# A seven-by-seven involution on one core: maps in tap order, an element-wise maximum, and eleven of forty-nine taps on GpSimd

## The chip, the cores and the metric

The kernel runs on one core of one Trainium2 chip. The metric is the device time of one execution in microseconds. Engines are named as in the profile: PE (TensorE), ACT (ScalarE), DVE (VectorE), POOL (GpSimd), SP (SyncE, which only issues DMAs here).

## What is computed

Three layers follow each other: an involution on a (4, 256, 56, 56) map, an attention layer on 256 channels, and a routed feed-forward layer. Only the involution is touched. Its core, with K = 7, 32 local groups and 8 shared channels a group:

```python
sub2 = x1[:, :, None] - unfold_patches(x2)          # 49 taps, 32 channels, plus 2 position channels
y = relu(bn_eval(feat, ...));  y = conv1x1(y, cw1)  # feat: (n, 34, 49, h*w)
y = relu(bn_eval(y, ...));     wgt = conv1x1(y, cw2, cb2)
wgt = softmax(wgt, axis=2)                          # over the 49 taps
for i in range(K):
    for j in range(K):
        patch = x3p[:, :, i:i + h, j:j + w].reshape(n, LOC, SHARE, h, w)
        out = out + patch * wgt[:, :, idx][:, :, None]
```

## The kernel before, in words

The involution has two parts. `project_stage` normalises x, makes x1, x2 and x3 with 1x1 convolutions and writes them to DRAM. `conv_stage` (from line 369) makes the weights and the weighted sum. Its partitions are 4 images x 32 groups. It works on blocks of 4 image rows (RW = 4), 14 blocks in all.

**Slots.** The work is a software pipeline of 15 slots (`slots`, line 432). In a slot every engine does the front half of block a (logits and their maximum) and the back half of block b = a - 1 (exponentials and weighted sum). The first slot has only a front half, the last only a back half, and thirteen have both.

**Front half, the chain.** The 49 taps are 7 tap rows i of 7 taps j. POOL forms z = x1 - x2 for a tap row (L453), 1568 elements a partition. ACT applies the first ReLU in place (L571). Then come two chunks c per tap row, 14 in a block, each of two image rows. PE's `first(c)` multiplies by cw1 in fp32 (L689) and adds the position features in bf16 (L694). ACT's `second(c)` applies the second ReLU out of PSUM into y2 (L578). PE's `second(c)` multiplies by cw2 (L703). ACT's `third(c)` copies the logits from PSUM to lg (L585). One pair of PSUM banks, 0 and 1, serves both layers, so chunk c + 1 starts when chunk c has been copied out. L689 reads y with the tap j as the fastest index, which is 224 elements apart in y1; lg is held as (pixel, tap), with the tap innermost. DVE reduces every tap row over its innermost axis to a maximum (L634), and then seven of these to one (L640). y1 has two buffers, so POOL's z for tap row i waits until both chunks of tap row i - 2 have gone through `first`:

```python
if not (a.early(1) and i < 2):
    pool.wait_ge(mm1, 2 * (q - 1))
```

**Back half.** POOL subtracts the maximum from the logits (`shift`, L463) and ACT takes the exponential (`expo`, L545). Of the taps, the first 40 go in 20 pairs to DVE: ACT copies a pair of weights to PSUM bank 2 or 3 (`weights`, L558), DVE multiplies them with the window (L654, 3584 elements), ACT copies the weights beside the products as denominators (L565), and PE adds the pair into PSUM banks 4 to 7 with identity matmuls (`add`, L711). The last OWN = 9 taps are POOL's: product (L480) and the denominator's copy (L481), into two buffers, own_a and the output buffer osb; PE adds them too. `own(k)` of POOL, for k of 2 and more, waits until PE has added own(k - 2). At the end DVE takes the reciprocal (L621) and multiplies (L625), and SP stores the block (L504).

**The written-out order.** A slot is a loop over ticks u, one per pair. `CH_AT` puts chunk c into tick c + 1. On PE a tick is: first(c), first tap of pair u, second(c), second tap of pair u, own tap if there is one. The own taps take the last ticks (`OWN_AT`, 11 to 19 before). `MAX_AT` and `FOLD_AT` place DVE's maxima, `EXP_NEXT` and `EXP_NOW` the exponentials, `FIRST_AT` the first ReLUs on ACT. POOL follows one list, in which z 5 stands ahead of own 0 and 1, and z 6 ahead of own 2:

```python
POOL_ORDER = [("z", 0), ("z", 1), ("shift", 2), ("shift", 3), ("z", 2), ("shift", 4), ("shift", 5), ("z", 3), ("shift", 6),
              ("z", 4), ("z", 5), ("own", 0), ("own", 1), ("z", 6)] + [("own", k) for k in range(2, OWN - 1)]
```

After the list come shift(a, 0), shift(a, 1) and the last own tap. Every engine's queue is in order: a wait holds up all that is behind it.

SP loads the planes window (L516) and the position features (L532). ACT issues sixteen small loads of constants before its first slot (L610 to L613).

Of the kernel before, what the change touches and what calls it, by code (L numbers as in the profile page):

```python
# [39 lines left out]
def project_stage(nc, x, par32, parp, proj_w, posw, posh, cw1pT, group_avg, planes, x2_dram, a1_dram, pf_dram, keep):  # L40

    ctx = ExitStack()
    with ctx:
# [54 lines left out]
        pf_out = sem("pf_out")  # L98
        cwp_out = sem("cwp_out")
# [10 lines left out]
        def _(sp):  # L110
            def position_features():

                sp.wait_ge(parts, NPARTS)
                for f in range(3):
                    for c in range(2):
                        sp.dma_start(pf_dram[2 * f + c].rearrange("i h x -> h i x"),
                                     fparts[c * H:(c + 1) * H, f]).then_inc(pf_out, 16)

                for w in range(3):
                    for f in range(3):  # L120
                        sp.dma_start(cw1p18[w * 6 + f * 2:w * 6 + f * 2 + 2, :], cwparts[:, w, :]).then_inc(cwp_out, 16)
# [25 lines left out]
            sp.wait_ge(pf_out, 16 * 6)  # L147
            sp.wait_ge(cwp_out, 16 * 9)
# [53 lines left out]
        def _(v):  # L202
# [21 lines left out]
            by_pixel = [pq[:, k, :].rearrange("p (j w) -> p w j", w=W) for k in range(2)]  # L224
            v.tensor_tensor(ud[:].rearrange("p (w j) -> p w j", j=K7), by_pixel[0], by_pixel[1], ALU.subtract).then_inc(pstep, 1)
# [97 lines left out]
OWN = 9  # L323
# [45 lines left out]
def conv_stage(nc, planes, x2_dram, a1_dram, pf_dram, cw1_bd, cw2_bd, ident_dram, conv_dram, keep):  # L369
    ctx = ExitStack()  # L370
    with ctx:
# [9 lines left out]
        lg = sb("lg", [P, K7, PW, K7])  # L381
# [42 lines left out]
        passed = sem("passed")  # L424

# [16 lines left out]
        def _(pool):  # L442
# [99 lines left out]
        def _(act):  # L542
# [10 lines left out]
            def weights(b, p):  # L553
# [4 lines left out]
                act.activation(ps[:, 2 + p % 2, 0:n * PW].rearrange("p (n h w) -> p n h w", h=RW, w=W), tap_pair(p),  # L558
                               ACT.Copy).then_inc(w_out, 1)

            def denominators(b, p):
# [3 lines left out]
                act.activation(prod[p % 2][:, 0:n, :, SHARE], tap_pair(p), ACT.Copy).then_inc(den_in, 1)  # L565

            def slot(a, b):
# [5 lines left out]
                def second(c):  # L573
                    g = a.g(c)
                    act.wait_ge(mm1, g + 1)
                    if not (a.early(1) and c < 1):
                        act.wait_ge(mm2, g)
                    act.activation(y2[:], ps[:, 0:2, 0:CW], ACT.Relu, scale=s2c[:], bias=u2c[:]).then_inc(relu2, 1)  # L578

                def third(c):  # L580
                    act.wait_ge(mm2, a.g(c) + 1)
                    i, h = c // 2, c % 2 * 2
                    if b and c % 2 == 0:
                        act.wait_ge(shifted, b.q(i) + 1)
                    act.activation(lg[:, i, h * W:(h + 2) * W].rearrange("p (h w) j -> p h (w j)", w=W), ps[:, 0:2, 0:CW],  # L585
                                   ACT.Identity, bias=par[:, CB2:CB2 + 1]).then_inc(logit, 1)

                for u in range(NPAIR_D):
# [18 lines left out]

            for g in range(B):
                q = slice(32 * g, 32 * g + 32)
                act.dma_start(cw1[q, :], cw1_bd[q, q]).then_inc(w_in, 16)  # L610
                act.dma_start(cw2[q, :], cw2_bd[q, q]).then_inc(w_in, 16)
                act.dma_start(ident[q, :], ident_dram[q, q]).then_inc(w_in, 16)
# [4 lines left out]
        def _(v):  # L617
# [11 lines left out]
            def slot(a, b):  # L629
                def rowmax(i):  # L630
                    v.wait_ge(logit, a.g(2 * i + 2))
                    if i == 0 and b and not b.early(1):
                        v.wait_ge(divided, 2 * b.n)
                    v.tensor_reduce(run[:, :, i], lg[:, i], AX.X, ALU.max).then_inc(ranmax, 1)  # L634

                def fold():
                    v.wait_ge(ranmax, K7 * (a.n + 1))
                    if b:
                        v.wait_ge(shifted, K7 * a.n)
                    v.tensor_reduce(mx[:], run[:], AX.X, ALU.max).then_inc(maxed, 1)  # L640

                def pair(p):
# [6 lines left out]
                    w = ps[:, 2 + p % 2, 0:n * PW].rearrange("p (n h w) -> p n h w", h=RW, w=W).unsqueeze(3).broadcast_to([P, n, RW, SHARE, W])  # L649
# [3 lines left out]
                    o = prod[p % 2][:, 0:n, :, 0:SHARE]  # L653
# [17 lines left out]
        def _(pe):  # L671
# [5 lines left out]
            def slot(a, b):  # L677
                def first(c):
# [4 lines left out]
                    if not (a.early(1) and c < 1):  # L683
                        await_ge(logit, a.g(c))
                    y, f = y1[a.qpar(i)], pf[a.qpar(i)]
                    for q in range(2):
                        for r in range(B):
                            h, at = 2 * hh + q, 64 * q + 32 * (r % 2)
                            pe.matmul(ps[at:at + 32, r // 2, 0:CW].rearrange("p (w j) -> p w j", j=K7), diag(cw1, r),  # L689
                                      y[32 * r:32 * r + 32, :, h * W:(h + 1) * W].rearrange("p j w -> p w j"), start=True, stop=False)  # L690
                    for q in range(2):
                        for r in range(B):
                            h, at = 2 * hh + q, 64 * q + 32 * (r % 2)
                            mm = pe.matmul(ps[at:at + 32, r // 2, 0:CW], cwp[32 * r:32 * r + 18, :], f[32 * r:32 * r + 18, h, :],  # L694
# [20 lines left out]
                def pair(p, k):  # L715
# [3 lines left out]
                    mm = add(prod[p % 2][:, k], p == 0 and k == 0, False)  # L719
# [3 lines left out]
                def own(k):  # L723
                    await_ge(own_ready, 2 * (OWN * b.n + k + 1))
# [6 lines left out]
                for u in range(NPAIR_D):  # L731
# [13 lines left out]
            pe.wait_ge(w_in, 16 * 4 * B)  # L745
# [1481 lines left out]
```

## Time and profile before

| what | value |
|---|---|
| median of the runs shown | 3922.48 us (3919.37 to 3923.53, 3 runs) |
| the profiled execution's own time | 3920.62 us |
| its span | 3918.8 us |
| PE, DVE, ACT, POOL busy | 83%, 65%, 52%, 47% |
| involution, first slot | PE starts at 193.4 us |
| involution, last store issued | about 1775 us |
| granted TensorE clock, mean | 0.917 |

Times in the trace are microseconds from the span's start. "Busy" counts each engine's own instructions; a timeline row gives start, duration, engine, line, operation, tiles and count, and in brackets the idle time before it and what ended that. The granted clock is 1.00 at 2.4 GHz and 0.50 at 1.2 GHz.

### The profile page before, as it was taken

The numbers are of one execution on the slowest core, as the hardware profiler recorded it, in microseconds if no ns is written. First come the engines' busy times: TensorE is split into PE (matmuls) and PEld (weight loads), VectorE is DVE, ScalarE is ACT, GpSimd is POOL, SyncE is SP. The second block draws the span as 40 slices with busy tenths as digits, with TensorE's granted clock in tenths as the row PEclk, the third lists the DMA queues.
The fourth block names the chain that finished last, engine by engine and source line by source line (L and its number), as shares of the span: only waits on it lengthen the run. The fifth ranks groups of instructions, "written<-read, shape, count | busy, mean of one in ns | idle before, by whom it ended". The sixth has DMA issues, their size and how long they took to land. (4 is left out here: it accounts for less than half of the span.)

```text
span 3918.8 us, 101868 instructions
## 1 busy us (share of the span) xinstructions
PE 3247.8 (83%) x42750; PEld 1559.7 (40%) x42750; DVE 2532.1 (65%) x2271; ACT 2038.2 (52%) x3476; POOL 1827.0 (47%) x948
## 2 busy tenths in 40 slices
PE   4649888888888898865899899989998999379897
PEld 1214343344444443432433343334433342256675
DVE  6218888888888889895645664566556553554411
ACT  1146666655555666632575556556655666352320
POOL 1137888888888888871422042103301240234332
PEclk9859999999999999997999999999999999689998
DMA  5610111111111111102111111110112010335443
GB/s 200 193 47 24 59 58 56 56 52 56 55 49 57 51 40 59 49 12 92 26 26 53 48 26 26 62 55 10 26 62 63 1 26 24 117 127 180 139 150 116
DMA packets 169631, 257.40 MB, mean 66 GB/s; under 512 B 81780, under 2 KB 128796, under 8 KB 166124
## 3 DMA queue, kind: packets, MB, share of 16 engines
q1 hardware_dynamic: 157120, 219.82, 18.6%
q0 software_dynamic: 11392, 31.02, 2.5%
q8 instruction: 359, 5.88, 0.6%
q14 instruction: 76, 0.62, 0.1%
q10 hardware_dynamic: 684, 0.05, 0.0%
HBM read 152.29 MB, written 79.27 MB: 59 GB/s over the span
## 5 line engine op out<-in xcount | busy, mean ns | idle before, releaser
L654 DVE TENSOR_TENSOR prod<-ps,win 128x3584 f32<-128x3584 f32 x280 | 1085.7, 3887 | 180.2 <-PE ps L711 110.6
L711 PE MATMUL ps<-prod,ident 32*32 32x504 f32 x17920 | 1038.7, 630 | 144.9 <-issue 70.1
L997 POOL TENSOR_TENSOR phk<-kv 128x768 f32<-128x768 f32 (+1 forms) x200 | 347.6, 1740 | 1090.7 <-ACT kv L1086 999.3
L711 PEld LDWEIGHTS ps<-prod,ident 32*32 32x32 f32 x17920 | 413.0, 107 | 404.6 <-issue 344.7
L1128 ACT ACTIVATE phq<-ps 128x896 f32<-128x896 f32 x448 | 384.2, 917 | 199.9 <-PE ps L1394 199.1
L463 POOL TENSOR_TENSOR ex<-lg,mx 128x1568 f32<-128x1568 f32 x98 | 426.0, 4373 | 28.0 <-DVE mx L640 27.8
L453 POOL TENSOR_TENSOR y<-a1w,x2w 128x1568 f32<-128x1568 f32 x98 | 320.0, 3275 | 181.0 <-PE ps L694 163.6
L689 PE MATMUL ps<-y,cw1bd 32*32 32x392 f32 x3136 | 332.6, 836 | 59.3 <-DMA cwp<-cw1p 34.0
L578 ACT ACTIVATE y<-ps,u2c,s2c 128x784 f32<-128x784 f32 x196 | 196.8, 1004 | 269.9 <-PE ps L694 269.9
L1394 PE MATMUL ps<-qst,sel 96*128 96x448 bf16 x1120 | 291.9, 364 | 25.9 <-ACT phq L1128 7.2
L480 POOL TENSOR_TENSOR own_a<-ex,win 128x1792 f32<-128x1792 f32 x70 | 259.8, 3711 | 104.5 <-PE ps L711 71.2
L1228 DVE TENSOR_TENSOR phk<-ps,kv 128x1280 f32<-128x1280 f32 (+1 forms) x200 | 295.6, 1481 | 2.2 <-ACT ps L1090 1.5
L1425 PE MATMUL ps<-phq,snt 128*32 128x448 f32 (+1 forms) x2240 | 272.4, 558 | 3.9 <-ACT phq L1130 3.9
L558 ACT ACTIVATE ps<-ex 128x448 f32<-128x448 f32 x280 | 150.2, 539 | 210.7 <-DVE prod L654 210.7
L1372 PE MATMUL ps<-phk,kv 128*32 128x288 f32 (+3 forms) x3200 | 239.2, 416 | 10.9 <-ACT phk L1095 5.7
L634 DVE TENSOR_REDUCE run<-lg 128x224 f32<-128x1568 f32 x98 | 174.3, 1778 | 105.0 <-ACT lg L585 105.0
L1353 PE MATMUL ps<-wkv_s,xn 128*128 128x256 f32 (+1 forms) x800 | 227.2, 409 | 15.7 <-ACT kv L1091 12.6
L480 POOL TENSOR_TENSOR osb<-ex,win 128x1792 f32<-128x1792 f32 x56 | 208.6, 3724 | 44.7 <-PE ps L711 44.7
L703 PE MATMUL ps<-y,cw2bd 32*32 32x392 f32 x3136 | 184.1, 523 | 42.8 <-ACT y L578 17.0
L1284 DVE TENSOR_TENSOR at<-ps,rd 128x448 f32<-128x448 f32 x56 | 35.0, 625 | 280.5 <-PE ps L1425 280.5
L585 ACT ACTIVATE lg<-ps,par 128x784 f32<-128x784 f32 x196 | 179.1, 914 | 61.2 <-PE ps L703 61.2
L1658 POOL DMA_INDIRECT yg<-rows_dram,dest x100 | 95.2, 952 | 232.7 <-DMA rows_dram<-yt 189.2
(253 smaller groups left out, 5062.1 us busy)
## 6 DMA issues: line engine op xcount, KB each, us to landing
win<-planes SPq DMA_DIRECT2D x14, 2480.0 KB, 8.8
pf<-pf_dram SPq DMA_DIRECT2D x392, 55.1 KB
qst<-qsp SPq DMA_DIRECT2D x96, 196.0 KB, 4.6
planes<-stage SPq DMA_DIRECT2D x7, 1984.0 KB, 7.2
xs<-in_x SPq DMA_DIRECT2D x8, 1568.0 KB, 21.3
conv_dram<-osb SPq DMA_DIRECT2D x56, 224.0 KB
t<-in_x SPq DMA_DIRECT2D x28, 448.0 KB, 3.9
xn<-conv_dram SPq DMA_DIRECT2D x28, 448.0 KB, 6.2
```

The lines of the kernel that those rows point to most:

```text
L453: pool.tensor_tensor(o, x1, x2, ALU.subtract).then_inc(z_ready, 1)
L463: pool.tensor_tensor(ex[:, i], l, m, ALU.subtract).then_inc(shifted, 1)
L480: pool.tensor_tensor(o[:, :, 0:SHARE], w.unsqueeze(2).broadcast_to([P, RW, SHARE, W]), xw, ALU.mult).then_inc(own_ready, 1)
L654: v.tensor_tensor(o, w, xw, ALU.mult).then_inc(prod_ready, 1)
L689: pe.matmul(ps[at:at + 32, r // 2, 0:CW].rearrange("p (w j) -> p w j", j=K7), diag(cw1, r), y[32 * r:32 * r + 32, :, h * W:(h + 1) * W].re ...
L711: mm = pe.matmul(ps[32 * h:32 * h + 32, 4 + r, 0:DENC], diag(ident, r), x[32 * r:32 * r + 32, h].rearrange("p s w -> p (s w)"), start=begi ...
L997: pool.tensor_tensor(phk[j % 2][0:r, :, ROT_V * DH:FLIN].rearrange("p h (r i) -> p h r i", i=DH), ki.unsqueeze(2).broadcast_to([r, HPG, RO ...
L1128: act.activation(dst, src, ACT.Square).then_inc(phq_done, 1)
L1228: v.tensor_tensor(phk[j % 2][0:r, :, DH:ROT_V * DH].rearrange("p h (r i) -> p h r i", i=DH), same.unsqueeze(2).broadcast_to([r, HPG, ROT_V ...
L1372: pe.matmul(ps[DH * h:DH * h + DH, f, 0:hi - lo], kv[j % 3][0:r, v0:v0 + DH], phk[j % 2][0:r, h, lo:hi], start=(j == 0), stop=(j == NT - 1))
L1394: mm = pe.matmul(ps[:, h, 0:CT], sel[:, f, :], qst[:, h, ch(c)], start=True, stop=True)
L1425: mm = pe.matmul(ps[DH * h:DH * h + DH, out_bank(hg, c), 0:CT], snt[0:kr, f, DH * h:DH * h + DH], phq[k % 2][0:kr, h, :], start=(f == 0), ...
```

## The change

1. **Tap order.** lg becomes (image row, tap, column), and L689 reads y and writes PSUM without rearrangement. The projection's position difference `ud` (L225) is made without rearrangement too. `shift` reads lg contiguously.
2. **Element-wise maximum.** The reductions over the innermost axis become `tensor_tensor` maxima of whole tap rows: nothing for tap row 0, six running maxima, and a fold of three dependent ones.
3. **First slot.** When there is no back half, the chain uses two pairs of PSUM banks (0, 1 and 4, 5) and a second y2 buffer, and an order of its own in which two chunks are in flight.
4. **Taps.** OWN is 11, so 38 taps remain for DVE: 19 pairs, 19 ticks. OWN_AT becomes 8 to 18. The last MAX_AT is tick 16, EXP_NEXT is closer together, and the parity of buffers follows `ppar`, as a block has an odd number of pairs.
5. **Denominators.** ACT copies those of POOL's taps, one at the end of each tick from 7 to 17, under a semaphore of its own.
6. **Small things.** Seven instead of sixteen loads of constants on ACT; two semaphores of the projection's stores become one.

POOL_ORDER is unchanged but for its longer range.

```diff
-            by_pixel = [pq[:, k, :].rearrange("p (j w) -> p w j", w=W) for k in range(2)]
-            v.tensor_tensor(ud[:].rearrange("p (w j) -> p w j", j=K7), by_pixel[0], by_pixel[1], ALU.subtract).then_inc(pstep, 1)
+            v.tensor_tensor(ud[:], pq[:, 0, :], pq[:, 1, :], ALU.subtract).then_inc(pstep, 1)
...
-OWN = 9
+OWN = 11
...
-MAX_AT = [CH_AT[2 * i + 1] + 3 for i in range(K7)]
+MAX_AT = [CH_AT[2 * i + 1] + 3 for i in range(K7 - 1)] + [CH_AT[-1] + 2]
...
-EXP_NEXT = {2: 2, 4: 3, 6: 4, 8: 5, 10: 6}
+EXP_NEXT = {2: 2, 3: 3, 5: 4, 6: 5, 8: 6}
 FIRST_AT = [0] + [2 * i - 1 for i in range(1, K7)]
...
+NMAX = K7 + 1
...
+    def ppar(self, p):
+        return (self.c * NPAIR_D + p) % 2
...
-        lg = sb("lg", [P, K7, PW, K7])
+        lg = sb("lg", [P, K7, RW, K7, W])
...
-        run = sb("run", [P, PW, K7])
+        run = sb("run", [P, RW, K7, W])
...
+        def chain_bank(b, c):
+            return 4 * (c % 2) if b is None else 0
...
-                l = lg[:, i].rearrange("p (h w) j -> p h j w", w=W)
                 m = mx[:].rearrange("p (h w) -> p h w", w=W).unsqueeze(2).broadcast_to([P, RW, K7, W])
-                pool.tensor_tensor(ex[:, i], l, m, ALU.subtract).then_inc(shifted, 1)
+                pool.tensor_tensor(ex[:, i], lg[:, i], m, ALU.subtract).then_inc(shifted, 1)
...
-                pool.tensor_copy(o[:, :, SHARE], w).then_inc(own_ready, 1)
...
+            def own_denominators(b, k):
+                i, j = (ND + k) // K7, (ND + k) % K7
+                act.wait_ge(exped, b.q(i) + 1)
+                if k == 0 and not b.early(1):
+                    act.wait_ge(acc_done, b.n)
+                if k == 1 and not b.early(1):
+                    act.wait_ge(stored, 16 * RW * b.n)
+                if k >= 2:
+                    act.wait_ge(own_used, (OWN - 1) * b.n + k - 1)
+                act.activation(own_buf[k % 2][:, :, SHARE], ex[:, i, :, j, :], ACT.Copy).then_inc(own_den, 1)
...
+                if b is None:
+                    first(0)
+                    for c in range(NCH):
+                        second(c)
+                        if c >= 1:
+                            third(c - 1)
+                        if c % 2 == 0 and c + 2 < NCH:
+                            first(c // 2 + 1)
+                    third(NCH - 1)
+                    expo(a, 0)
+                    expo(a, 1)
-                for u in range(NPAIR_D):
+                for u in range(NPAIR_D if b else 0):
...
+                    if b and u + 1 in OWN_AT:
+                        own_denominators(b, OWN_AT.index(u + 1))
...
-                    v.tensor_reduce(run[:, :, i], lg[:, i], AX.X, ALU.max).then_inc(ranmax, 1)
+                    if i > 1:
+                        v.wait_ge(ranmax, NMAX * a.n + i - 1)
+                    v.tensor_tensor(run[:], lg[:, i], lg[:, 0] if i == 1 else run[:], ALU.max).then_inc(ranmax, 1)
...
+                    v.tensor_tensor(run[:, :, 0:3], run[:, :, 0:3], run[:, :, 4:7], ALU.max).then_inc(ranmax, 1)
+                    v.wait_ge(ranmax, NMAX * a.n + K7)
+                    v.tensor_tensor(run[:, :, 0:2], run[:, :, 0:2], run[:, :, 2:4], ALU.max).then_inc(ranmax, 1)
+                    v.wait_ge(ranmax, NMAX * a.n + K7 + 1)
                     if b:
                         v.wait_ge(shifted, K7 * a.n)
-                    v.tensor_reduce(mx[:], run[:], AX.X, ALU.max).then_inc(maxed, 1)
+                    v.tensor_tensor(mx[:].rearrange("p (h w) -> p h w", w=W), run[:, :, 0], run[:, :, 1], ALU.max).then_inc(maxed, 1)
...
-                            pe.matmul(ps[at:at + 32, r // 2, 0:CW].rearrange("p (w j) -> p w j", j=K7), diag(cw1, r),
-                                      y[32 * r:32 * r + 32, :, h * W:(h + 1) * W].rearrange("p j w -> p w j"), start=True, stop=False)
+                            pe.matmul(ps[at:at + 32, k + r // 2, 0:CW].rearrange("p (j w) -> p j w", w=W), diag(cw1, r),
+                                      y[32 * r:32 * r + 32, :, h * W:(h + 1) * W], start=True, stop=False)
...
-                    await_ge(own_ready, 2 * (OWN * b.n + k + 1))
+                    pe.wait_ge(own_den, OWN * b.n + k + 1)
+                    await_ge(own_ready, OWN * b.n + k + 1)
...
+                if b is None:
+                    first(0)
+                    first(1)
+                    for c in range(NCH):
+                        second(c)
+                        if c + 2 < NCH:
+                            first(c + 2)
```

## Rows read from the trace of the kernel before

**Rows 1.** Windows: busy us (count) of PE, PEld, DVE, ACT, POOL; PEclk; DMA

```profile
193.00:280.00 87.00, 48.77 (x560) 10.66 (x560) 14.30 (x8) 36.52 (x35) 16.64 (x6) 0.50 0.12 40
290.00:1684.00 1394.00, 1205.68 (x27632) 566.23 (x27632) 1221.47 (x388) 856.28 (x1066) 1152.94 (x415) 0.93 0.17 51
```

**Rows 2.** Timeline of VectorE: the first product of two slots in a row

```profile
717.62 3.89 DVE L654 TENSOR_TENSOR prod<-ps,win 128x3584 f32<-128x3584 f32 x1 [4.30 <-ACT ps L558]
...
824.33 3.89 DVE L654 TENSOR_TENSOR prod<-ps,win 128x3584 f32<-128x3584 f32 x1 [4.39 <-ACT ps L558]
```

**Rows 3.** Timeline of ScalarE, the same slot: second ReLU of ticks 1, 8, 14

```profile
730.46 1.01 ACT L578 ACTIVATE y<-ps,u2c,s2c 128x784 f32<-128x784 f32 x1 [6.23 <-PE ps L694]
...
765.20 1.00 ACT L578 ACTIVATE y<-ps,u2c,s2c 128x784 f32<-128x784 f32 x1 [0.52 <-PE ps L694]
...
797.36 1.00 ACT L578 ACTIVATE y<-ps,u2c,s2c 128x784 f32<-128x784 f32 x1 [2.69 <-PE ps L694]
```

**Rows 4.** Timeline of TensorE in tick 2: first layer, features, second layer

```profile
733.65 1.49 PE L689 MATMUL ps<-y,cw1bd 32*32 32x392 f32 x9
...
734.98 0.40 PE L694 MATMUL ps<-pf,cwp 18*32 18x392 bf16 x8
...
736.57 0.56 PE L703 MATMUL ps<-y,cw2bd 32*32 32x392 f32 x8
...
736.90 0.56 PE L703 MATMUL ps<-y,cw2bd 32*32 32x392 f32 x8
```

**Rows 5.** Timeline of ScalarE: an exponential in the chain and the next ReLU

```profile
738.37 1.50 ACT L545 ACTIVATE ex<-ex 128x1568 f32<-128x1568 f32 x1
740.34 1.00 ACT L578 ACTIVATE y<-ps,u2c,s2c 128x784 f32<-128x784 f32 x1 [0.47 <-PE ps L694]
```

**Rows 6.** Timelines of GpSimd at tick 8 and TensorE in tick 13

```profile
765.24 3.27 POOL L453 TENSOR_TENSOR y<-a1w,x2w 128x1568 f32<-128x1568 f32 x1 [6.60 <-PE ps L694]
769.72 3.73 POOL L480 TENSOR_TENSOR own_a<-ex,win 128x1792 f32<-128x1792 f32 x1 [1.21 <-ACT ex L545]
...
794.27 1.36 PE L711 MATMUL ps<-own_a,ident 32*32 32x504 f32 x26
```

**Rows 7.** TensorE: a pair after a gap, the window's clock, a warm pair

```profile
705.30 4.02 PE L711 MATMUL ps<-prod,ident 32*32 32x504 f32 x64 [4.05 <-issue]
...
704.20:711.00 6.80, 5.70 (x99) 2.67 (x102) 6.37 (x3) 1.62 (x3) 6.80 (x3) 0.50 0.01 2
...
1699.88 2.31 PE L711 MATMUL ps<-prod,ident 32*32 32x504 f32 x64 [1.16 <-issue]
```

**Rows 8.** Timeline of GpSimd in the slot's tail: own tap 5, subtractions

```profile
801.63 3.73 POOL L480 TENSOR_TENSOR osb<-ex,win 128x1792 f32<-128x1792 f32 x1 [1.72 <-PE ps L711]
...
813.57 8.65 POOL L463 TENSOR_TENSOR ex<-lg,mx 128x1568 f32<-128x1568 f32 x2
```

**Rows 9.** By line (ns min/median/max), attention windows (as rows 1), one VectorE row

```profile
L634 DVE TENSOR_REDUCE run<-lg x98: 1776/1778/1790, 204.9 to 1664.3; 128x224 f32<-128x1568 f32 x98
...
L1188 DVE TENSOR_TENSOR qr<-at,qsp x56: 616/620/627, 1842.0 to 3090.2; 128x448 f32<-128x448 f32 x56
...
1940.00:2030.00 90.00, 81.60 (x462) 22.19 (x460) 35.41 (x32) 70.48 (x89) 0.00 (x0) 0.98 0.01 3
2040.00:2080.00 40.00, 40.00 (x504) 24.42 (x500) 30.15 (x37) 20.17 (x90) 31.04 (x19) 1.00 0.01 3
...
2039.70 1.48 DVE L1228 TENSOR_TENSOR phk<-ps,kv 128x1280 f32<-128x1280 f32 x1
```

**Rows 10.** First slot: last constant load, first matmuls, last logit copy

```profile
185.60 0.75 ACTq L613 DMA_DIRECT2D cwp<-cw1p  x1
...
193.43 1.56 PE L689 MATMUL ps<-y,cw1bd 32*32 32x392 f32 x16 [34.01 <-DMA cwp<-cw1p]
...
274.91 0.91 ACT L585 ACTIVATE lg<-ps,par 128x784 f32<-128x784 f32 x1 [1.80 <-PE ps L703]
```

**Rows 11.** Timeline of VectorE in the last slot: eighteen products on end

```profile
1695.89 68.45 DVE L654 TENSOR_TENSOR prod<-ps,win 128x3584 f32<-128x3584 f32 x18 [0.48 <-PE ps L711]
```

More of the change, by code:

```diff
@@ L390, in conv_stage @@
         cwp = sb("cwp32", [P, REL], BF16)
-        run = sb("run", [P, PW, K7])
+        run = sb("run", [P, RW, K7, W])
         mx = sb("mx", [P, PW])
-        den = run[:].rearrange("p x i -> p (x i)")[:, 0:B * W].rearrange("p (b w) -> p b w", w=W)
+        den = run[:].rearrange("p h j w -> p (h j w)")[:, 0:B * W].rearrange("p (b w) -> p b w", w=W)
         cw1 = sb("cw1bd", [P, REL])
@@ L573, in second @@
                 def second(c):
-                    g = a.g(c)
+                    g, k = a.g(c), chain_bank(b, c)
                     act.wait_ge(mm1, g + 1)
-                    if not (a.early(1) and c < 1):
+                    if b is None:
+                        if c >= 2:
+                            act.wait_ge(mm2, g - 1)
+                    else:
                         act.wait_ge(mm2, g)
-                    act.activation(y2[:], ps[:, 0:2, 0:CW], ACT.Relu, scale=s2c[:], bias=u2c[:]).then_inc(relu2, 1)
+                    o = y2_odd if k else y2[:]
+                    act.activation(o, ps[:, k:k + 2, 0:CW], ACT.Relu, scale=s2c[:], bias=u2c[:]).then_inc(relu2, 1)
                 def third(c):
                     act.wait_ge(mm2, a.g(c) + 1)
-                    i, h = c // 2, c % 2 * 2
+                    i, h, k = c // 2, c % 2 * 2, chain_bank(b, c)
                     if b and c % 2 == 0:
                         act.wait_ge(shifted, b.q(i) + 1)
-                    act.activation(lg[:, i, h * W:(h + 2) * W].rearrange("p (h w) j -> p h (w j)", w=W), ps[:, 0:2, 0:CW],
+                    act.activation(lg[:, i, h:h + 2].rearrange("p h j w -> p h (j w)"), ps[:, k:k + 2, 0:CW],
                                    ACT.Identity, bias=par[:, CB2:CB2 + 1]).then_inc(logit, 1)
-                for u in range(NPAIR_D):
+                if b is None:
[10 more added lines that the diff above has]
+                for u in range(NPAIR_D if b else 0):
                     if a and u in CH_AT:
@@ L606, in slot @@
                     denominators(a, 0)
+            for o, w in ((cw1, cw1_bd), (cw2, cw2_bd), (ident, ident_dram)):
+                block0 = w[0:REL, 0:REL]
+                act.dma_start(o[:], bass.AP(block0.tensor, block0.offset, [[0, B]] + list(block0.ap))).then_inc(w_in, 16)
             for g in range(B):
[L609 to L612, printed above, removed]
                 act.dma_start(cwp[32 * g:32 * g + 18, :], cw1p18[:, 0:REL]).then_inc(w_in, 16)
@@ L682, in first @@
                         pe.wait_ge(pf_in[a.qpar(i)], 16 * B * a.qhalf(i))
-                    if not (a.early(1) and c < 1):
+                    k = chain_bank(b, c)
+                    if b is None:
+                        if c >= 2:
+                            await_ge(logit, a.g(c) - 1)
+                    else:
                         await_ge(logit, a.g(c))
@@ L702, in second @@
                             at = 64 * k + 32 * (r % 2)
-                            mm = pe.matmul(ps[at:at + 32, r // 2, 0:CW], diag(cw2, r), y2[32 * r:32 * r + 32, k, :], start=True, stop=True)
+                            mm = pe.matmul(ps[at:at + 32, m + r // 2, 0:CW], diag(cw2, r), y[32 * r:32 * r + 32, k, :], start=True, stop=True)
                     mm.then_inc(mm2, 1)
@@ L718, in pair @@
                         await_ge(prod_ready, NPAIR_D * b.n + p + 1)
-                    mm = add(prod[p % 2][:, k], p == 0 and k == 0, False)
+                    mm = add(prod[b.ppar(p)][:, k], p == 0 and k == 0, False)
                     if 2 * p + k == min(2 * p + 1, ND - 1):
@@ L729, in own @@
                         mm.then_inc(acc_done, 1)
-                for u in range(NPAIR_D):
+                if b is None:
+                    first(0)
[4 more added lines that the diff above has]
+                            first(c + 2)
+                for u in range(NPAIR_D if b else 0):
                     if a and u in CH_AT:
```

35 lines of the change are left out of this document (20 added, 15 removed).

## The prediction

> **What bounds the kernel now.** I read the busy time by stage first: the involution's first slot, 193 to 280 us, has TensorE busy 48.8 of 87 us at a clock share of 0.50, and the stretch with both halves, 290 to 1684 us, has no engine full: TensorE 1206, VectorE 1221, GpSimd 1153 of 1394 us [rows 1]. So neither stage is bound by an engine's sum; a loop of waits must set the pace. The timeline gives the period: VectorE's first product of a slot starts at 717.62 and again at 824.33, 106.71 us [rows 2]. ScalarE's second-layer ReLU marks the fourteen chain ticks; call its start S1 to S14. S1 is 730.46, S8 765.20, S14 797.36 [rows 3]. Thus the slot is 12.84 us to S1, 34.74 for seven ticks of 4.96, 32.16 for six more (three of 4.96, three of 5.76 with a GpSimd tap on TensorE), and 26.97 from S14 to the next slot. VectorE at 824.33 had sat idle 4.39 us for ScalarE's weights: the chain, then its tail, is the path.
>
> **Chain ticks.** Inside one tick the strided first layer's 16 issues run from 733.65 to 734.98, while eight of the second layer's, same columns but contiguous, start 0.33 apart from the next eight [rows 4]. In tap order the first layer is contiguous too: 1.33 becomes 0.67, so every tick and the way to S1 lose 0.66 us. Chain ticks are then 4.30, and own-tap ticks, on which TensorE is full, 5.76 - 0.66 = 5.10. But ScalarE is in the loop: in tick 2 the 1.50 us exponential starts at 738.37, 2.94 us after S2 (S1 + 4.97), and the next S found only 0.47 us of idle [rows 5]. Taking 0.66 off leaves no slack: a tick with one such operation is 4.36. The new schedule puts an exponential and a first-layer ReLU together in ticks 3 and 5, 1.41 us more each: 5.77. Tick 7 carries a ReLU and the first denominator copy (224 elements; the 784-element copy takes 0.91 [rows 10], so at most 0.4): 4.7. S1 to S8 is 3 x 4.36 + 4.30 + 2 x 5.77 + 4.7 = 33.6.
>
> **The taps that start at tick 8.** With nineteen ticks and eleven taps the first own tap is due in tick 8, where it was 11. GpSimd's order isn't changed, so tap 0 stands behind z5, and z5 waits for tick 8's first layer: it started at 765.24, 0.04 after S8, took 3.27, and a tap product takes 3.73 [rows 6]. The product is ready 7.1 us after S8. TensorE issues own taps in order, and 3.09 us pass from an own tap's first matmul to the next S (794.27 to 797.36 [rows 3, 6]), 2.43 without the stride. So tick 8 lasts 9.55, not 5.10. Tap 1 is in time. Tap 2 stands behind z6, which waits for tick 10: the same 9.55. The other four are 5.10. S8 to S14 is 19.1 + 20.4 = 39.5, where it was 32.16. What is queued behind the waiting tap on TensorE is the next chunk's first layer, hence the whole chain.
>
> **The clock.** Each such wait leaves TensorE idle some 4 us. After an idle 4.05 us the pair of taps took 4.02 instead of 2.31 us, and the clock share was 0.50 for 6.8 us, 5.7 of them working [rows 7]. One gap so costs between 1.7 and 2.9; nothing if the clock does not fall. I take 2.0, near the pair's: 4.0 a slot.
>
> **The tail.** Before, three taps follow at 801.63, 4.27 us after S14, one every 3.98, then two subtractions of 4.33 from 813.57, then 2.1 to the product [rows 8]. After: own8 starts at the same 4.27, own8 and own9 take 3.66 each without their copy, and the subtractions read contiguous elements; z5's 3.27 for as many elements is the nearest row [rows 6], 4.33 the other end. 4.27 + 7.3 + 6.5 + 2.1 = 20.2. Copies moved to ScalarE are placed behind products two ticks old, so their waits are met, and TensorE's extra wait for them hides under the product (3.73).
>
> Sum without more: 12.2 + 33.6 + 39.5 + 4.0 + 20.2 = 109.5, 2.8 above before.
>
> **The maximum.** VectorE's reduce (1.78 us, one input [rows 9]) becomes a maximum of two SBUF tensors, by the products' rate (3.89 for 3584 elements [rows 2]) 1.75, six instead of seven, and a fold of three dependent ones of 0.9, 0.65 and 0.4. By itself that hides. But no row shows a VectorE operation with two SBUF inputs beside a running GpSimd one: from 1940 to 2030 us, where VectorE runs L1188 on two SBUF tensors, GpSimd has nothing, and from 2040 to 2080, where GpSimd runs 31 of 40 us, VectorE's long operation reads ps and kv, one of them PSUM [rows 9]. So its price lies between nothing and waiting out each GpSimd operation in progress. Up to S14 such waits fall into VectorE's slack. In the fold they don't: row maximum 6 ends some 5.3 after S14 with own8 about to run. If the fold waits for own8 only, the maximum is ready at 11.1, and products 16, 17, 18 follow, 18 behind a 4.0 us pair at half clock: next slot at 23.5. If own9 slips in between two of its parts, 26.7. Against 20.2 that is 3.3 to 6.5 a slot. I take waiting, and its middle, 4.9, since every pair seen side by side has at most one SBUF input: the period is 114.4, 7.7 above before, x 13 slots = +100.
> The Trainium skill, SBUF - State Buffer (Who interferes with whom), says that a VectorE instruction with two SBUF inputs contends with a GpSimd instruction that reads SBUF, the later one waiting it out, while a reduce does not. By it the sum has this term; without it the sum ends at 3913. No row here shows the wait itself.
>
> **First and last slot.** Before, TensorE starts at 193.43, 7.1 us after the last of sixteen small ScalarE DMA issues (185.60 + 0.75), behind the window load; with seven issues the last leaves about 180.3, so 187.4 at the latest: -6.0. The fourteenth copy ended at 275.82, so a chunk took 5.9 [rows 10]. With two banks the loop is ReLU 1.0, copy 0.91, first layer 1.1 and latencies, 3.25 a chunk, if TensorE, now busy 5.5 us on end at the start, wakes to full clock; at half clock 4.7 (1.56 per layer). 48.7 us instead of 82.4: -33.7, or -14.4. Two shorter subtractions: -1.9. Together -41.6. The feature loads have some 9 us each and stay hidden. The last slot runs at VectorE's 68.45 / 18 = 3.80 a product [rows 11]; one fewer: -3.8. The projection's one strided subtract and the merged semaphores are off the path: nothing, and under 1 us if they weren't.
>
> Sum: -41.6 + 100 - 3.8 = +54.6 on the profiled execution's 3920.6, which is 1.9 below the median: **3975**.
>
> **Rivals.** (1) Nothing waits between VectorE and GpSimd: 13 x 2.8 = +36, total 3911, and 3861 if the two gaps don't lower the clock. This is the case on the other side: the first slot's 45 us decides as long as a slot grows by less than 3.5 us. For it: all 98 reduces took 1776 to 1790 ns [rows 9], most of them in stretches where GpSimd works. Chance 0.32. (2) The stall at tick 8 and 10 isn't there because something lets z5 run early: 12.2 + 33.6 + 6 x 5.1 + 20.2 = 96.6, -131, total about 3745. The wait in the code and 765.24 speak against: 0.08. (3) The strided read isn't what makes the first layer slow, so tap order brings nothing there: + 0.66 x 14 x 13 = 120, total 4095. Rows 4 speak against: 0.04. (4) The first slot stays at half clock: +19 on any; with the forecast 3994, inside its own bounds. The forecast: 0.56, its own range 3935 to 4020.
>
> **Numbers.** A measurement of this kernel can tell 0.2% (8 us). Faster: most of (1) and (2), 0.31; same: a slice of (1), 0.09; slower: 0.60. The range 3860 to 4020 leaves out (2), (3) and the ends, 0.19.
>
> **What would show it.** Own-tap waits: S8 to S9 and S10 to S11 near 9.5 us, with TensorE waiting for GpSimd and the clock falling behind them. First-layer matmuls near 0.49 us, not 0.84. Subtractions near 3.3. For the forecast: maxima or GpSimd operations lengthened or delayed against each other, and S14 to the next slot 23 to 27 us; near 20 proves (1). The first slot's chunk spacing 3.3 at clock 1.0. Wrong is the whole if the period falls below 106.7.

## The result, and the profile after

The changed kernel takes **3956.8 us** (median; 3952.82 to 3962.75, 4 runs) against 3923.01 us before (3919.37 to 3924.28, 4 runs): ratio 1.0092, 95% interval 1.0077 to 1.0107 (the two medians alone give 1.0086, inside it). It is slower by 34 us; the forecast was slower by 54.6 us, at 3975. The profiled execution's span is 3954.6 us (before 3918.8), its mean granted clock 0.913 (0.917).

Timeline of VectorE, changed kernel: the first product of the same slot and of the next, and between them the tail's maximum.

```profile
786.11 3.88 DVE L694 TENSOR_TENSOR prod<-ps,win 128x3584 f32<-128x3584 f32 x1
790.03 1.79 DVE L670 TENSOR_TENSOR run<-lg,run 128x1568 f32<-128x1568 f32 x1
791.86 4.24 DVE L674 TENSOR_TENSOR run<-run 128x672 f32<-128x672 f32 x1
796.13 4.00 DVE L676 TENSOR_TENSOR run<-run 128x448 f32<-128x448 f32 x1
800.26 0.39 DVE L680 TENSOR_TENSOR mx<-run 128x224 f32<-128x224 f32 x1
800.57 7.68 DVE L694 TENSOR_TENSOR prod<-ps,win 128x3584 f32<-128x3584 f32 x2
808.68 3.89 DVE L694 TENSOR_TENSOR prod<-ps,win 128x3584 f32<-128x3584 f32 x1 [0.43 <-PE ps L757]
812.83 3.89 DVE L694 TENSOR_TENSOR prod<-ps,win 128x3584 f32<-128x3584 f32 x1 [0.25 <-ACT ps L563]
```

The slot began at 698.51, so it lasts 114.32 us; it was 106.71 [rows 2]. Two fold steps of 672 and 448 elements take 4.24 and 4.00 us where a row maximum of 1568 takes 1.79. What GpSimd does meanwhile (its timeline, same stretch):

```profile
785.88 3.89 POOL L486 TENSOR_TENSOR osb<-ex,win 128x1792 f32<-128x1792 f32 x1 [1.35 <-PE ps L757]
791.13 4.25 POOL L486 TENSOR_TENSOR own_a<-ex,win 128x1792 f32<-128x1792 f32 x1 [1.36 <-PE ps L757]
795.34 4.31 POOL L486 TENSOR_TENSOR osb<-ex,win 128x1792 f32<-128x1792 f32 x1
800.81 7.00 POOL L469 TENSOR_TENSOR ex<-lg,mx 128x1568 f32<-128x1568 f32 x2 [1.16 <-DVE mx L680]
```

The first fold step ends at 796.10 and the second at 800.13, 0.7 and 0.5 us after GpSimd's taps at 791.13 and 795.34 have ended (795.38, 799.65). Each step lasts as long as the tap beside it. By line (ns: shortest, median, longest) 13 of the 14 folds are so; the fourteenth, in the first slot, has no tap beside it and takes 0.86 and 0.63 us. The running maxima vary threefold:

```profile
L670 DVE TENSOR_TENSOR run<-lg,run x70: 1774/2560/5214, 208.2 to 1703.4; 128x1568 f32<-128x1568 f32 x70
...
L674 DVE TENSOR_TENSOR run<-run x14: 857/4222/4242, 233.2 to 1705.2; 128x672 f32<-128x672 f32 x14
...
L676 DVE TENSOR_TENSOR run<-run x14: 626/4002/4006, 234.1 to 1709.5; 128x448 f32<-128x448 f32 x14
```

**The waits of ticks 8 and 10.** ScalarE's second ReLUs, then GpSimd, then TensorE:

```profile
744.56 0.99 ACT L598 ACTIVATE y<-ps,u2c,s2c 128x784 f32<-128x784 f32 x1
755.20 1.01 ACT L598 ACTIVATE y<-ps,u2c,s2c 128x784 f32<-128x784 f32 x1 [5.93 <-PE ps L738]
```

```profile
744.27 3.29 POOL L459 TENSOR_TENSOR y<-a1w,x2w 128x1568 f32<-128x1568 f32 x1 [6.81 <-PE ps L738]
747.51 3.71 POOL L486 TENSOR_TENSOR own_a<-ex,win 128x1792 f32<-128x1792 f32 x1
```

```profile
751.32 1.99 PE L757 MATMUL ps<-own_a,ident 32*32 32x504 f32 x32 [3.63 <-issue]
752.97 1.51 PE L733 MATMUL ps<-y,cw1bd 32*32 32x392 f32 x9
```

GpSimd stood idle 6.81 us for tick 8's first layer, then did z5, then own tap 0; TensorE stood 3.63 us for that tap ("issue" names no releaser, but it ends as the tap does) and came back slow: the granted clock was 0.50 in the 4.70 us that follow (columns as [rows 1]). S8 to S9 is 10.64 us.

```profile
751.30:756.00 4.70, 4.68 (x87) 2.37 (x88) 4.70 (x2) 0.80 (x1) 3.56 (x1) 0.50 0.01 3
```

The whole, measured from the first product of each slot (P0), in us; S1, S8 and S14 are the starts of ScalarE's second ReLU in ticks 1, 8 and 14, as in the prediction:

| stretch | before | after | forecast |
|---|---|---|---|
| start to first P0 | 290.08 | 244.20 (-45.9) | -41.6 |
| 13 periods, mean | 107.24 | 114.00 (+87.9 in all) | +100 |
| last P0 to the end | 2234.6 | 2228.4 (-6.2) | -3.8 |
| span | 3918.8 | 3954.6 (+35.8) | +54.6 |
| in a mean slot: P0 to S1 | 13.26 | 12.87 | |
| S1 to S8 | 34.83 | 33.61 | |
| S8 to S14 | 32.18 | 41.44 | |
| S14 to next P0 (tail) | 26.97 | 26.07 | |

The third row holds more than the involution's last slot. From the last P0 to the end of the last division (before L625, after L657) it is 87.26 us before and 83.27 after: -4.0. The other 2.2 us lie in the layers behind it, which the change doesn't touch; that part of the span runs from 2137 to 2151 us over the thirteen traces of this document.

### The profile page after: what moved, and what is told of

Read it like the earlier page. It is cut to its first block and busy times, and to the rows that moved or that the text cites. A ratio compares the mean times of both kernels' runs of the same rounds, so it can differ in the third digit from the quotient of the medians.

```text
span 3954.6 us, 102145 instructions
## 1 busy us (share of the span) xinstructions
PE 3138.8 (79%) x42750; PEld 1587.8 (40%) x42750; DVE 2634.9 (67%) x2271; ACT 2053.7 (52%) x3602; POOL 1849.7 (47%) x850
## 5 line engine op out<-in xcount | busy, mean ns | idle before, releaser
L694 DVE TENSOR_TENSOR prod<-ps,win 128x3584 f32<-128x3584 f32 x266 | 1030.4, 3887 | 155.1 <-PE ps L757 142.5
L757 PE MATMUL ps<-prod,ident 32*32 32x504 f32 x17024 | 956.8, 646 | 221.7 <-issue 150.6
L486 POOL TENSOR_TENSOR own_a<-ex,win 128x1792 f32<-128x1792 f32 x84 | 339.3, 4039 | 70.8 <-PE ps L757 56.2
L469 POOL TENSOR_TENSOR ex<-lg,mx 128x1568 f32<-128x1568 f32 x98 | 344.7, 3538 | 30.9 <-DVE mx L680 30.7
L486 POOL TENSOR_TENSOR osb<-ex,win 128x1792 f32<-128x1792 f32 x70 | 269.6, 3851 | 17.9 <-PE ps L757 17.5
L733 PE MATMUL ps<-y,cw1bd 32*32 32x392 f32 x3136 | 236.8, 549 | 51.4 <-DMA cwp<-cw1p 26.2
L1407 PE MATMUL ps<-wkv_s,xn 128*128 128x256 f32 (+1 forms) x800 | 225.9, 407 | 15.3 <-ACT kv L1145 12.2
L670 DVE TENSOR_TENSOR run<-lg,run 128x1568 f32<-128x1568 f32 x70 | 216.0, 3086 | 20.8 <-ACT lg L605 20.4
L757 PE MATMUL ps<-own_a,ident 32*32 32x504 f32 x2688 | 148.8, 732 | 98.2 <-issue 98.2
L1448 PEld LDWEIGHTS ps<-qst,sel 96*128 96x128 bf16 x1120 | 87.4, 99 | 292.9 <-ACT phq L1182 198.0
```

The costliest lines, as they stand in the source:

```text
L469: pool.tensor_tensor(ex[:, i], lg[:, i], m, ALU.subtract).then_inc(shifted, 1)
L694: v.tensor_tensor(o, w, xw, ALU.mult).then_inc(prod_ready, 1)
L733: pe.matmul(ps[at:at + 32, k + r // 2, 0:CW].rearrange("p (j w) -> p j w", w=W), diag(cw1, r), y[32 * r:32 * r + 32, :, h * W:(h + 1) * W] ...
L757: mm = pe.matmul(ps[32 * h:32 * h + 32, 4 + r, 0:DENC], diag(ident, r), x[32 * r:32 * r + 32, h].rearrange("p s w -> p (s w)"), start=begi ...
L1448: mm = pe.matmul(ps[:, h, 0:CT], sel[:, f, :], qst[:, h, ch(c)], start=True, stop=True)
```

## The experiments

All were timed beside the kernel before, whose median was 3921.45 (9 runs), 3919.51 (13) and 3918.72 (7) in the three groups: the first with reduce_back, taps_first, reduce_and_taps and one_bank_first_slot, the third with fold_by_reduce and the two hybrids, the second with the rest. One table first; stretches are means over the 13 slots, in us, read as above.

| run | median us | ratio (95%) | P0 to S1 | S1 to S8 | S8 to S14 | tail | period |
|---|---|---|---|---|---|---|---|
| before | 3923.0 | | 13.3 | 34.8 | 32.2 | 27.0 | 107.2 |
| after | 3956.8 | 1.0092 (1.0077-1.0107) | 12.9 | 33.6 | 41.4 | 26.1 | 114.0 |
| maximum_alone | 3955.3 | 1.0088 (1.0068-1.0108) | 13.2 | 35.0 | 32.2 | 30.0 | 110.4 |
| tap_order_alone | 3915.6 | 0.9986 (0.9974-0.9998) | 13.1 | 34.2 | 32.4 | 26.9 | 106.6 |
| one_bank_first_slot | 3995.9 | 1.0195 (1.0176-1.0213) | 12.9 | 33.6 | 41.4 | 26.1 | 114.0 |
| reduce_back | 3910.0 | 0.9966 (0.9949-0.9983) | 13.1 | 33.7 | 41.6 | 22.2 | 110.6 |
| fold_by_reduce | 3886.9 | 0.9922 (0.9899-0.9944) | 12.8 | 33.6 | 41.1 | 21.4 | 108.8 |
| taps_first | 3872.1 | 0.9868 (0.9851-0.9884) | 12.9 | 33.6 | 34.3 | 26.6 | 107.4 |
| nine_taps | 3967.8 | 1.0118 (1.0096-1.0140) | 13.0 | 33.3 | 32.2 | 36.0 | 114.4 |
| reduce_and_taps | 3810.4 | 0.9710 (0.9693-0.9728) | 12.8 | 33.7 | 32.4 | 23.9 | 102.7 |
| pixel_logits | 3864.2 | 0.9856 (0.9837-0.9876) | 13.2 | 38.6 | 31.5 | 22.4 | 105.6 |
| hybrid_and_taps | 3810.5 | 0.9729 (0.9703-0.9755) | 12.6 | 33.6 | 34.7 | 21.8 | 102.8 |
| hybrid_taps_exponentials | 3796.3 | 0.9688 (0.9665-0.9712) | 13.0 | 32.1 | 35.1 | 21.6 | 101.9 |

**maximum_alone**: in the kernel before, `tensor_reduce` becomes the running maxima and the fold of three, nothing else.

> The kernel before with one edit: the reduces become element-wise maxima of whole tap rows and a fold of three. Theory (the maxima wait for GpSimd's operations, and GpSimd's for them): from the trace of the changed kernel, last row maximum and fold take 10.4 us in the tail instead of 3.6. The maximum is then ready some 1.3 us after GpSimd's queue of taps would have begun the subtractions, and products 16 to 18 end 12.3 us after it: 2.8 us a slot, 13 slots, 3957 us (3940 to 3970). Rival (VectorE and GpSimd don't wait for each other, the maximum only looks long in the record): the fold is hidden behind GpSimd's taps, 3922 us within 8.

3955.3 us: the theory holds, and the rival falls. Of the slot's stretches only the tail grew by more than 0.2 us, from 26.97 to 29.99. GpSimd's side of it, in which even its copy of 224 elements (0.37 us elsewhere) waits for a row maximum:

```profile
819.79 1.95 POOL L482 COPY osb<-ex 128x224 f32<-128x224 f32 x1
821.71 4.30 POOL L481 TENSOR_TENSOR own_a<-ex,win 128x1792 f32<-128x1792 f32 x1
```

and VectorE's, same stretch:

```profile
818.92 2.59 DVE L639 TENSOR_TENSOR run<-lg,run 128x1568 f32<-128x1568 f32 x1
821.55 0.92 DVE L643 TENSOR_TENSOR run<-run 128x672 f32<-128x672 f32 x1
822.50 4.02 DVE L645 TENSOR_TENSOR run<-run 128x448 f32<-128x448 f32 x1
```

The wait is mutual: the maximum ends at 821.51, the copy at 821.74; then GpSimd's tap goes first, to 826.01, and the second fold step ends behind it, at 826.52. In a tick with slack this is free, in the tail it is not.

**reduce_back**: in the changed kernel,

```diff
-                    v.tensor_tensor(run[:], lg[:, i], lg[:, 0] if i == 1 else run[:], ALU.max).then_inc(ranmax, 1)
+                    v.tensor_reduce(run[:, :, i], lg[:, i].rearrange("p h j w -> p h w j"), AX.X, ALU.max).then_inc(ranmax, 1)
```

and the fold likewise one reduce.

> The changed kernel with VectorE's maxima turned back into reduces of one tensor (over the tap axis of the new layout, seven and one), and nothing else. Theory A, the two-input maxima and GpSimd's products wait for each other: no VectorE or GpSimd operation is lengthened any more (subtractions 3.3 us, taps 3.7), the tail from S14 to the next slot falls from 26.2 to about 20.2 us, the period from 114.3 to about 108.4, in all 13 x 6 = 77 us less than the changed kernel's 3957, so about 3880. Theory B, the lengthened records are only how the profile draws a wait for something else, and the tail is set by products 16 to 18 on TensorE's slow clock: period within 1.5 us of 114.3, total 3940 to 3960. If a reduce over a strided axis is slower than 1.78 us, both get up to 10 us more.

3910: between the two. The wait goes, as theory A says (GpSimd's longest tap product in this run is 3.73 us), and another price comes: over an axis whose steps are 56 elements apart the reduce takes 3.14 us, where over the innermost axis it took 1.78 [rows 9]. Timeline of VectorE, tail of reduce_back:

```profile
779.43 3.14 DVE L666 TENSOR_REDUCE run<-lg 128x224 f32<-128x1568 f32 x1
782.60 3.11 DVE L672 TENSOR_REDUCE mx<-run 128x224 f32<-128x1568 f32 x1
785.62 7.68 DVE L686 TENSOR_TENSOR prod<-ps,win 128x3584 f32<-128x3584 f32 x2
```

It is 6.2 us from the last row maximum to the product instead of 10.5, and GpSimd's taps beside it are back at 3.7.

**fold_by_reduce**: the running maxima stay, only the fold's three steps become one strided reduce.

> The changed kernel with one edit: the fold's three dependent maxima become one reduce over the strided tap axis; the six running maxima stay. Theory (the wait for GpSimd that costs is the fold's: 4.24 and 4.00 us where the sizes give about 0.7 and 0.5): last row maximum and fold take 1.8 + 3.1 us instead of 10.4, the maximum is ready 8.7 us after S14, and the tail is then GpSimd's queue, about 21.2 us for 26.07: 13 slots, 63 us, 3893 us. Rival (the fold was as long because its accesses are strided or dependent, and the running maxima carry the wait): the tail stays above 24 us, 3930 to 3957.

3886.9, tail 21.39, as the theory had it (3893, 21.2). So 4.7 us a slot of the maximum's price sit in the fold alone. What the fold's place in the slot does has no run of its own: the change moved it from tick 17 to tick 16, and in maximum_alone, where it stays at tick 17, the tail grew by 3.0.

**taps_first**: own taps ahead of z5 and z6 in GpSimd's list.

```diff
-              ("z", 4), ("z", 5), ("own", 0), ("own", 1), ("z", 6)] + [("own", k) for k in range(2, OWN - 1)]
+              ("z", 4), ("own", 0), ("own", 1), ("z", 5), ("own", 2), ("z", 6)] + [("own", k) for k in range(3, OWN - 1)]
```

> The changed kernel with one change in GpSimd's order: own taps 0 and 1 ahead of z5, own tap 2 ahead of z6. Theory A (own tap 0 and 2 come late because z5 and z6 stand ahead of them and wait for the chain): the two ticks of 10.6 us become 5.1, S8 to S14 falls from 42.1 to some 31 us, the period by 9 to 11.6 us, the total to 3807 to 3840. The maxima stay two-input ones, so operations stay lengthened and may take back some of it. Theory B (VectorE's 19 products, maxima and their waits bound the slot, so the late taps are only where its slack shows): the period falls by less than 4 us, total above 3905.

3872.1. Ticks 8 and 10 are 5.04 and 5.05 us now, the stall is gone; its cause is shown. But S8 to S14 is 34.3, not the 30.3 of six such ticks: in the slot that starts at 671.34 tick 11 is 8.37 us, and over the slots ticks 11 and 13 together take 3.6 to 5.3 us more than two of 5.05. The total is 32 us above the upper end of the expectation. In that slot GpSimd works without a gap from 713.85 to 750.74, two of its taps taking 5.27 and 5.34 us for 3.7 and a z 4.82 for 3.27, each beside a running maximum. With all maxima as reduces in the same order (reduce_and_taps) the stretch is 32.4, so about 2 us of it come with the element-wise maxima.

**reduce_and_taps**: both edits.

> Both edits together: reduces of one tensor, and own taps 0 to 2 ahead of z5 and z6. Theory A: the two costs lie one behind the other on the same path, so the gains add: period about 96.7 us (12.5 + 33.5 + 30.5 + 20.2), total about 3728 us, below both kernels. Theory B: one of them hides behind the other; the gain over the better of the two single edits is under 30 us.

3810.4 us: 146 below the changed kernel, 15 more than the two edits bring apart (47 and 85), so both lie on the path, one after the other, as theory A says. But 82 us are missing from the expectation. Windows 700 to 1500 us of this run (columns as [rows 1]):

```profile
700.00:1500.00 800.00, 641.08 (x16584) 342.70 (x16572) 782.85 (x227) 517.81 (x705) 684.68 (x196) 0.94 0.19 56
```

VectorE is busy 782.85 of 800 us: it is the bound. Once the waits are gone, eight reduces of 3.14 us each in a slot fill it.

**tap_order_alone**: the kernel before with only the layout changed.

> The kernel before with one edit: maps and logits in tap order, the maxima still reduces, now over a strided axis. Theory A (my steps as they stand: 0.66 us off each of 14 first layers and 1.65 off the subtractions, VectorE has room): 10.9 us a slot, 3780 us. Theory B (the strided reduce takes 3.14 us, not 1.78, as in the run with the reduces turned back, so VectorE has 20 x 3.84 + 8 x 3.14 + 3.6 = 105.5 us of work a slot and becomes the bound): a period of 106 to 107, 3895 to 3925 us.

3915.6, theory B. The same windows:

```profile
700.00:1500.00 800.00, 637.05 (x15852) 320.02 (x15846) 780.66 (x225) 484.94 (x610) 631.32 (x241) 0.92 0.18 55
```

The chain's single ticks did fall to 4.35 us, but three others grew (5.28, 7.61 and 8.65 us in one slot), as is to be expected beside a VectorE that is 98% busy. The tap order needs a cheaper maximum to be worth anything; the kernel before had VectorE at 700.31 here.

**pixel_logits**: reduce_and_taps with lg put back to (pixel, tap), turned by ScalarE's copy.

```diff
-                    act.activation(lg[:, i, h:h + 2].rearrange("p h j w -> p h (j w)"), ps[:, k:k + 2, 0:CW],
+                    act.activation(lg[:, i, h * W:(h + 2) * W].rearrange("p (h w) j -> p h j w", w=W),
+                                   ps[:, k:k + 2, 0:CW].rearrange("p h (j w) -> p h j w", w=W),
```

> The run with reduces and taps in another order (3810 us), with the logits put back to (pixel, tap): ScalarE's copy out of PSUM turns the axes, the reduces run over the innermost axis, the subtraction reads with a stride. TensorE keeps its contiguous first layer. Theory (VectorE is the bound in that run: its strided reduces take 3.14 us each, 99 of 102.7 us a slot are busy): reduces of 1.78 us free 10.9 us of VectorE, the tail is then GpSimd's, 11.9 + 8.65 + 2.1 = 22.6, period 100.6, 3783 us. If nothing but GpSimd's longer subtraction counts: 3810 to 3832. If the copy's strided write is slow (say 1.5 us for 0.91), 14 x 0.6 x 13 more: 3890.

3864.2: the third case by its cause, though not by its number (3890). VectorE has room again (682.55 of 800 us) and the tail is 22.4, worked out as 22.6, but the copy, which now writes SBUF in steps of 28 bytes:

```profile
L606 ACT ACTIVATE lg<-ps,par x196: 1627/1709/1767, 190.7 to 1617.8; 128x784 f32<-128x784 f32 x196
```

1.71 us for 0.91 [rows 10], in the chain once a tick: S1 to S8 is 38.6, which was 33.7. From S8 to S14, where a tick also holds a GpSimd tap on TensorE, it costs nothing (31.5, which was 32.4); hence the 26 us less than 3890. The turn has to be paid by somebody: TensorE paid 0.66 a chunk for it, VectorE 1.36 a tap row, ScalarE 0.80 a chunk.

**nine_taps**: `OWN = 9` in the changed kernel.

> The changed kernel with OWN = 9: twenty ticks, own taps due in ticks 11 to 19. Theory (the eleven taps bring the first own tap to tick 8, where it has to wait behind z5, and tap 2 behind z6): those two waits go, S8 to S14 becomes about 28.5 us, the tail one product longer, 30: period 105, last slot 3.8 longer, about 3840 us. Rival (the eleven taps pay by themselves, since two products and a tick fewer are on the path): slower than the changed kernel, above 3957 us.

3967.8 us, 11 above the changed kernel (by the traces the period grows by 0.4 and the last slot by 4.0): my theory fell. The two waits went (ticks 8 to 10 are 4.40, 4.35 and 4.24), but tick 11 grew to 8.15 and the tail is 36.0, not 30. Timeline of GpSimd:

```profile
786.71 4.30 POOL L486 TENSOR_TENSOR own_a<-ex,win 128x1792 f32<-128x1792 f32 x1
801.92 3.74 POOL L486 TENSOR_TENSOR osb<-ex,win 128x1792 f32<-128x1792 f32 x1 [10.91 <-PE ps L757]
805.60 7.01 POOL L469 TENSOR_TENSOR ex<-lg,mx 128x1568 f32<-128x1568 f32 x2
```

Own tap 7 needs the buffer of own tap 5. TensorE adds that one in tick 16, behind product 16, and VectorE makes product 16 only after its long fold (791.93 us; TensorE adds own tap 5 from 799.24). The subtractions stand behind own tap 7. With eleven taps the two taps ahead of the subtractions need buffers of ticks 14 and 15, before the fold. So the eleven taps do two things: they bring a wait to ticks 8 and 10, and they take one out of the tail. The rival won, though for this reason and not for the one it named.

**one_bank_first_slot**: the first slot through one pair of banks again.

> The changed kernel with the first slot's chain as it was: one pair of banks, one y2, the old order. Theory A (the first slot's gain is the two chunks in flight and the full clock that follows): TensorE stays at half clock there, a chunk takes 5.8 us, and the total rises by 30 to 36 us to about 3990, while the period of the full slots stays 114.3. Theory B (the gain came from the earlier start and the contiguous first layer alone): the total rises by less than 10 us.

3995.9: theory A, a little above its range. The clock stays at 0.50 from 187 to 280 us, two chunks take 11.7 us, and the period is unchanged. The two banks and their order are worth 39 us by the medians and 36.8 by the traces: the first P0 comes at 281.02 instead of 244.20. The rest of the first slot's gain, 290.08 to 281.02, is left for the earlier start and the contiguous reads, which no run separates.

**hybrid_and_taps**: fold by one reduce, running maxima kept, own taps first.

> The same fold by one reduce, with GpSimd's own taps 0 and 2 ahead of z5 and z6. Theory (in the run with all reduces and this order, 3810 us, VectorE is the bound with 98% of the stretch busy; six running maxima of some 3.1 us and one reduce are 21.6 us of work instead of 25.1): period 102.7 becomes 100 to 101, 3780 us (3770 to 3800). Rival (the running maxima lengthen GpSimd's operations as well, whose queue then sets the pace): 3810 or above.

3810.5: the rival's number. VectorE is busy 750.30 of 800 us, which was 782.85 in reduce_and_taps, and GpSimd 731.38, which was 684.68. In the running maxima both lengthen. VectorE's timeline, then GpSimd's:

```profile
707.70 4.61 DVE L670 TENSOR_TENSOR run<-lg,run 128x1568 f32<-128x1568 f32 x1
719.83 4.57 DVE L670 TENSOR_TENSOR run<-lg,run 128x1568 f32<-128x1568 f32 x1
```

```profile
706.95 3.71 POOL L486 TENSOR_TENSOR own_a<-ex,win 128x1792 f32<-128x1792 f32 x1
710.62 4.81 POOL L459 TENSOR_TENSOR y<-a1w,x2w 128x1568 f32<-128x1568 f32 x1
715.38 3.70 POOL L486 TENSOR_TENSOR osb<-ex,win 128x1792 f32<-128x1792 f32 x1
719.05 3.69 POOL L486 TENSOR_TENSOR own_a<-ex,win 128x1792 f32<-128x1792 f32 x1
722.71 5.26 POOL L486 TENSOR_TENSOR osb<-ex,win 128x1792 f32<-128x1792 f32 x1
```

The maximum of 707.70 waits until the tap of 706.95 ends at 710.66 and then takes its 1.7 us; z, recorded from 710.62, is 4.81 long for 3.27. The same at 719.83. That GpSimd's queue alone sets the pace, as the rival says, is not shown: in this slot GpSimd works without a gap from 694.82 to 731.62, and VectorE from 697.35 to 737.49.

**hybrid_taps_exponentials**: `EXP_NEXT` 2, 3, 5, 6, 8 becomes 2, 4, 6, 6, 8.

> As the hybrid, with the exponentials of rows 2 to 6 in ticks 2, 4, 6, 6, 8 instead of 2, 3, 5, 6, 8, so that only one tick holds two long ScalarE operations instead of two ticks with an exponential and a first ReLU. Theory A (ticks 3 and 5 are 1.41 us longer for that, and the chain is the path there): S1 to S8 falls from 33.6 to 30.8, and 36 us go, to about 3745. Theory B (VectorE is full over the slot, and what the chain wins early it waits for later): within 8 us of the hybrid.

3796.3, the fastest, 3.1% below the kernel before. 14 us, between A and B. Theory A left a term out: in the slot from 646.44 ticks 3 and 5 are 4.34 us each, 1.41 less, as it says, but tick 6, which now holds two exponentials, is 5.74, 1.4 more. So S1 to S8 falls by 1.5 in the mean (33.62 to 32.13), not by 2.8. P0 to S1 and S8 to S14 give 0.4 back each; which wait that is stays open.

## Why the prediction was right, and where it was off

- **Ticks 1 to 8** (33.6): 33.53 in the same slot. Ticks 3 and 5, with an exponential and a ReLU together, 5.74 and 5.75 (forecast 5.77), tick 7 4.62 (4.7). First-layer matmuls have a median of 0.488 us (the forecast named 0.49). This term was exact.
- **P0 to S1** (12.2): 12.52. The sum takes the stride off once, 0.66 us; only 0.32 came of it.
- **The waits of ticks 8 and 10** (9.55 each, with 4.0 for the clock): 10.64 and 10.60, and the tick between 5.70 instead of 5.10. Over the forecast's ticks that is 2.7 us a slot, all of it put down to the clock, and not 4.0: the price of a pair at half clock was too high for these two gaps. S8 to S14 was 42.1 for 43.5, and 41.4 in the mean. taps_first shows the cause.
- **The subtraction** (3.25 each): 3.50 (7.00 for two), so contiguous reading takes 0.83 off 4.33, not 1.08.
- **The maximum** (4.9 a slot, from 3.3 to 6.5): 4.7 (26.07 less the 21.39 of fold_by_reduce, whose fold itself still takes 3.1), and the mechanism was the one given: the fold's steps wait for GpSimd's taps. maximum_alone shows it without the rest of the change. Own tap 9 does slip in between two steps, in nearly every slot, so it is the upper of my two cases (26.7): the tail of this slot is 26.17, where the middle gave 25.1. (Without this term the forecast's own numbers end at 3911, as its rival 1 has it, and not at 3913.) The Trainium skill, SBUF - State Buffer (Who interferes with whom), gave the rule that made me take this term: the engine that issued first holds the shared ports for its whole instruction, a reduce never contends. The traces here agree in both: 4.24 and 4.00 us beside GpSimd's 4.25 and 4.31; and in tap_order_alone, where GpSimd is busy 631 of 800 us, all 98 reduces take 3.07 to 3.25 us.
- **The 13 slots** (+100): +87.9. The forecast's period, 114.4, was right to 0.4, and to 0.1 in the slot that was read. That closeness is in part luck: there the tail was 1.1 us longer than forecast and the way to S1 0.3, and S8 to S14 was 1.4 shorter. Its increase was moreover taken against the one slot read, 106.71, and the mean of the 13 was 107.24. That is 6.9 us of the 12.1 missing; the rest is 114.4 against the mean of 114.0.
- **First slot** (-41.6): -45.9. TensorE starts at 186.45 (187.4 at the latest) and two chunks take 6.27 us (second ReLUs at 193.85, 200.12 and 206.39), 3.13 each for 3.25; the clock is 1.00 from 197 to 231 us, so rival 4 is out. From TensorE's start to the end of the fourteenth logit copy it is 44.85 us, not 48.7: the forecast's 48.7 is fifteen chunks of 3.25, and there are fourteen.
- **Last slot** (-3.8): -4.0. The table's -6.2 has 2.2 us of layers that did not change.
- **The total** (+54.6): +35.8 in the spans. Of the 18.8 us between them 12.1 are the slots, 4.3 the first slot, and 2.4 what lies behind the last P0.
- **Rivals.** (1), no waits between VectorE and GpSimd, 3911: out. The kernel comes near it only where maxima are turned back into reduces: 3910 with all of them, 3887 with the fold alone. (2) out: GpSimd waits in the code's order. (3) out: the first layer's matmuls have a median of 488 ns for 835.

So the sign came from two kinds of wait, of about 5 and 7 us a slot, against a first slot won once. What I did not see is what the change's parts are for each other: the tap order alone would have filled VectorE, for which the element-wise maximum is the way out, and the eleven taps relieve a tail which the slow fold makes long. One part has no run of its own: the denominators that moved from GpSimd to ScalarE.

## What to carry to other kernels

An operation moved from one SBUF input to two is not priced by its elements alone when GpSimd works beside it: look at what runs there, and make the short dependent steps (a fold) one reduce, which fold_by_reduce shows, or put them where GpSimd is idle, which no run here tries. When the number of work items on an engine changes but the order of its list does not, go through the list for what now falls due ahead of what stands behind it. And take the mean period of all slots, not one slot, as the base that an increase is counted from.

## What was not expected of the hardware

- A reduce over a strided axis costs more: 3.14 us for 1568 elements at steps of 224 bytes, 1.78 contiguous. The Trainium skill, SBUF - State Buffer (SBUF: two separate sides), has a note that accesses which go to a new 16-byte line each time pay a penalty; the trace agrees, with 3.14 us for 1.78. ScalarE's copy of 784 elements from PSUM takes 1.71 us when it writes SBUF in steps of 28 bytes, and 0.91 when it writes without gaps.
- TensorE's fp32 operand at steps of 896 bytes cost 0.66 us per 16 matmuls at clock 1.00 (1.33 us from the start of the first layer to the start of the features before [rows 4], and 0.66 in the changed kernel, 192.74 to 193.40) and nothing at 0.50: 1.56 us for 16 in the first slot before [rows 10] and after (186.45).
- GpSimd's operations are lengthened too, beside a VectorE maximum of two SBUF inputs: a tap by up to 1.6 us (3.7 to 5.3), and in maximum_alone even a copy of 224 elements (0.37 to 1.95 us).
